# A recurrent attention layer with gated low-rank experts: twelve input tiles ahead, the weight product as one block, and exponentials moved to ScalarE

### What does this kernel compute?

```python
xn = layernorm(x)                                  # x: 16 x 2048 x 1024, no scale or shift
q = (xn @ W_q.T).reshape(B, S, 8, 64);  k = (xn @ W_k.T).reshape(B, S, 8, 64)
v = xn @ W_v.T
b = (q * k).sum(-1) / 8
a = -softplus((xn @ W_alpha_w.T + W_alpha_b).reshape(B, S, 8, 64)).sum(-1)
# per head h, in time order, kept in logs with signs:
#   ln_t = logaddexp(a_t + ln_{t-1}, b_t)
#   n_t  = exp(a_t) * n_{t-1} + exp(b_t) * v_t
#   y_t  = sum over h of n_t[h] / exp(ln_t[h])
s = y @ W_o.T
gating = softmax(xn @ router_w.T + router_b)
g = silu(xn @ base_w.T + base_b + 2 * sum_e gating_e * (xn @ lora_A) @ lora_B[e])
out = x + s * g
```

### Which lines change?

- Six head tiles instead of four are projected first, and x tiles 0 to 11 are loaded ahead: nine into three buffers each of `xb`, `pzb` and `area` (`xbuf`), and the last three into `xb` again; tiles 0 and 1 go on SyncE's queue, the others and all weights on GpSimd's in a new order.
- The product W_v W_o stands as one block behind the projections of ten tiles, in four PSUM banks instead of two; a common `schedule` orders the tiles, the product's blocks and the chains `c`.
- From tile 13 on, alpha's bias is started by a two-row matmul between the carry's matmuls (`mix`) on other rows of the array, instead of a 128-row matmul of its own.
- GpSimd only masks; ScalarE adds the exponent's offset as a bias, in eight exponentials of one head each.
- The head's transposes are issued later among the projections, a first activation loads a table early, `carry_weights` is split off `decays`, and in the drain the gates' softmax comes a step later and the chains' transposes after `base`.

```diff
 
-HEAD = 4
...
+    NXH = 12
...
+        def xbuf(i):
+            if 3 <= i < 6:
+                return pzb[:, (i - 3) * D:(i - 2) * D]
+            if 6 <= i < 9:
+                return area[:, (i - 3) * D:(i - 2) * D]
+            return xb[:, (i % 3) * D:(i % 3 + 1) * D]
...
         def al_bank(i):
-            return bank[0] if i == 0 else bank[5]
+            return bank[4] if i < HEAD and i % 2 == 0 else bank[5]
+
+        def al(i):
+            return q_sb if i < HEAD and i % 2 == 1 else al_sb
...
         def xT_bank(i):
-            return B1h if i < HEAD and i % 2 == 1 else B3h
+            return B1h if i < L and i % 2 == 1 else B3h
+
+        def rm_bank(i):
+            if i < HEAD:
+                return bank[(0, 6, 0, 6, 0, 7)[i]]
+            return bank[4] if i < L else bank[3]
+
+        def vo_bank(kb, hf):
+            return bank[6 * (kb % 2) + hf]
 
...
+        def schedule(n):
+            chain = {3: 2, 5: 3, 7: 4, 9: 5}
+            for i in range(L):
+                yield i, None, chain.get(i)
+            chain = {0: 6, 2: 7, 4: 8, 6: 9}
+            for kb in range(KCH):
+                yield None, kb, chain.get(kb)
+            for st in range(L, n):
+                yield st, None, st
+
+
+        def ln_tile(i):
+            t = {7: 10, 8: 11}.get(i) if i < L else i + 2
+            return t if t is not None and t < NS else None
+
+        def xT_tile(i):
+            t = {1: 8, 2: 9, 9: 10}.get(i) if i < L else i + 1
+            return t if t is not None and t < NS else None
...
-                if i >= 3:
-                    e.wait_ge(s_xn, i - 2)
-                e.dma_start(xb[:, (i % 3) * D:(i % 3 + 1) * D], dx[s, r, :]).then_inc(s_xhead[i % 3], 16)
-
-            load_x(0)
+                if i >= 9:
+                    e.wait_ge(s_xn, i - 8)
+                e.dma_start(xbuf(i), dx[s, r, :]).then_inc(s_xhead[i], 16)
...
+            e.memset(sg[:], 1.0).then_inc(s_const, 1)
             load_w("wq", dwq, wq_h, 0)
             load_w("wq", dwq, wq_h, 1)
-            load_x(1)
...
-            load_x(2)
+            for i in range(2, HEAD):
+                load_x(i)
             load_w("wk", dwk, wk_h, 0)
             load_w("wk", dwk, wk_h, 1)
...
-            load_x(3)
+            for i in range(HEAD, L):
+                load_x(i)
             load_w("wal", dwal, wal_h, 0)
+            load_w("wal", dwal, wal_h, 1)
...
+            for i in range(L, NXH):
+                load_x(i)
+
+            e.wait_ge(s_qsb, 1)
             load_w("wv", dwv, wv_h, 0)
-            load_x(6)
             load_w("wv", dwv, wv_h, 1)
+            e.wait_ge(s_qsb, HEAD)
+            load_w("wo", dwo, wo_h, 0)
+            load_w("wo", dwo, wo_h, 1)
...
-            def exponents(w):
+            def mask(w):
 
                 t = pzb[:, (w % 3) * D:(w % 3 + 1) * D].rearrange("p (t h) -> p t h", h=H)
-                b = (w // 2 % 2) * 120 + 32 * (w % 2)
-                e.wait_ge(s_bkc, w // 2 + 1)
                 e.wait_ge(s_pzb[w % 3], 16 * (w // 3 + 1))
-                e.tensor_tensor(t, t, bkc[:, b:b + 8].unsqueeze(1).to_broadcast([128, 128, H]),
-                                op=ALU.add).then_inc(s_arg, 1)
-                e.wait_ge(s_arg, w + 1)
                 e.affine_select(out=t, in_=t, compare_op=ALU.is_ge, fill=-1e30, base=0,
                                 pattern=[[1, 128], [0, H]], channel_multiplier=-1).then_inc(s_msk, 1)
...
+            for i, kb, c in schedule(NS + L + 1):
+                if i is not None and 0 <= i - L - 1 < NS - 1:
+                    out_add(i - L - 1)
+                if c is not None:
+                    if 0 <= c - 8 < NS:
+                        wst_round(c - 8)
+                    if c % 2 == 0 and 0 <= c // 2 - 2 < NP:
+                        state_weights(c // 2 - 2)
+                    if 0 <= c - 5 < NS:
+                        mask(c - 5)
+                    if c == 5:
+
+                        load_w("wb", dwb, wb_h, 0)
+                        load_w("wb", dwb, wb_h, 1)
 
...
             def alpha(i):
                 j = i - L
                 if i == 0:
-                    e.wait_ge(s_wab, 3)
+                    e.wait_ge(s_const, 6)
+                    e.wait_ge(s_wab, 8)
+                    e.wait_ge(s_qsb, HEAD)
                 elif i == 1:
                     e.wait_ge(s_prod, HEAD)
                 else:
-                    e.wait_ge(s_eal, i)
+                    e.wait_ge(s_eal, i - 1 if i < HEAD else i)
                 if j >= 1:
 
                     e.wait_ge(s_uhi, j)
-                e.matmul(al_bank(i)[:], ones_h[:], wab_h[:], start=True, stop=False)
+                if not beside_carry(i):
+                    e.matmul(al_bank(i)[:], ones_h[0:2, :], wab_h[0:2, :], start=True, stop=False)
                 proj(al_bank(i), i, wal_h, "wal", first=False).then_inc(s_al, 1)
+
+            def beside_carry(i):
+
+                return i - 1 - L >= 2
...
             def vo(kb):
 
                 for hf in range(2):
-                    if kb > 0:
-                        e.wait_ge((s_voa, s_vod)[hf], kb)
+
+                    if kb >= 2:
+                        e.wait_ge((s_voa, s_vod)[hf], kb - 1)
+                    elif kb == 1:
+                        e.wait_ge((s_qsb, s_prod)[hf], L)
                     elif hf == 0:
-                        e.wait_ge(s_eal, 1)
+                        e.wait_ge(s_lg, HEAD)
+                    else:
+                        e.wait_ge(s_xnt, L)
                     for m in range(8):
...
-                        ins = e.matmul(bank[hf][:],
+                        ins = e.matmul(vo_bank(kb, hf)[:],
...
+                if j + L + 1 < NS and beside_carry(j + L + 1):
+                    r = 32 * (1 - j % 2)
+                    e.wait_ge(s_uhi, j + 1)
+                    e.matmul(al_bank(j + L + 1)[:], ones_h[r:r + 2, :], wab_h[r:r + 2, :],
+                             start=True, stop=False)
...
             xT(0)
             for i in range(HEAD):
-                xT(i + 1)
+                if i == 0:
+                    xT(1)
                 q(i)
+                if 0 < i < HEAD - 1:
+                    xT(i + 1)
             for i in range(HEAD):
                 k(i)
-            for st in range(NS + L):
-                i, j = st, st - L
+                if i in (3, 5):
+                    xT(HEAD + i // 2 - 1)
+
+            def chains(c):
+                if c % 2 == 0 and 0 <= c // 2 - 2 < NP:
+                    gates(c // 2 - 2)
+                if c % 2 == 0 and 0 <= c // 2 - 1 < NP:
+                    ab_rows(c // 2 - 1)
+                if c % 2 == 1 and 0 <= c // 2 - 1 < NP:
+                    back(c // 2 - 1)
+
+            for i, kb, c in schedule(NS + L):
+                if kb is not None:
+                    vo(kb)
+                    if c is not None:
+                        chains(c)
+                    continue
+                j = i - L
                 if HEAD <= i < NS:
                     q(i)
-                    if i + 1 < NS:
-                        xT(i + 1)
+                if i >= HEAD and xT_tile(i) is not None:
+                    xT(xT_tile(i))
+                if HEAD <= i < NS:
                     k(i)
-                for kb in vo_blocks(st)[0:1]:
-                    vo(kb)
                 if i < NS:
                     alpha(i)
-
-                if st % 2 == 0 and 0 <= st // 2 - 2 < NP:
-                    gates(st // 2 - 2)
-                if st % 2 == 0 and 0 <= st // 2 - 1 < NP:
-                    ab_rows(st // 2 - 1)
-                if st % 2 == 1 and 0 <= st // 2 - 1 < NP:
-                    back(st // 2 - 1)
-                if i < NS and j < 0:
-                    rm(i)
-                for kb in vo_blocks(st)[1:2]:
-                    vo(kb)
+                if i < HEAD and xT_tile(i) is not None:
+                    xT(xT_tile(i))
+                if c is not None and i < NS:
+                    chains(c)
                 if j >= 0:
                     u(j)
-                    if i < NS:
-                        rm(i)
+                if i < NS:
+                    rm(i)
+                if j >= 0:
                     base(j)
+                if i >= NS:
+                    chains(c)
+                if j >= 0:
                     mix(j)
                     if j % 2 == 1 and j // 2 < NP - 1:
                         state(j // 2)
...
+            def carry_weights(p):
+                po = p % RP
+                if p >= RP:
+                    e.wait_ge(s_ncf, p - RP + 1)
+                e.wait_ge(s_pt, p + 1)
+                for r in (0, 64):
+                    e.activation(out=epr[r:r + 40, po:po + 1], in_=pt[:, 127:128],
+                                 func=AF.Exp).then_inc(s_ep, 1)
                 e.wait_ge(s_pz, p + 1)
                 if p >= RP:
                     e.wait_ge(s_s, 2 * (2 * (p - RP) + 1) + 2)
...
             def w_exp(w):
+
```

(195 more changed lines are left out.)

197 lines of the change are left out of this document (71 added, 126 removed).

### Where does the old version spend its time?

One profiled execution on the slowest core, in us unless ns is written; L12 is line 12 of the kernel. 1 busy time (PEld: TensorE's weight loads), 2 busy tenths in 40 slices (PEclk: granted clock), 3 DMA queues, 4 the chain that ended last, 5 costly groups with the idle time before them and its releaser, 6 DMA issues.

```text
span 575.3 us, 10598 instructions; the slowest of 8 cores (563.8 to 575.3 us)
## 1 busy us (share of the span) xinstructions
PE 521.9 (91%) x2824; PEld 239.5 (42%) x2824; DVE 386.7 (67%) x734; ACT 308.3 (54%) x544; POOL 250.6 (44%) x202
## 2 busy tenths in 40 slices
PE   0479789798999999999999999999999997899996
PEld 0234334353444444444444444444444443344442
DVE  1525675677778787888777777777777556546534
ACT  1232443434466767666766565656666656556521
POOL 5210104560355544444444445555555445487232
PEclk9969899798999999999999999999999999899999
DMA  7999597232434544444445554445333333353331
GB/s 150 216 209 194 124 193 195 82 111 81 139 112 140 149 128 122 137 141 143 143 117 147 148 148 148 147 144 150 113 110 111 111 111 111 110 147 148 128 130 73
DMA packets 25566, 78.49 MB, mean 136 GB/s; under 512 B 7074, under 2 KB 7202, under 8 KB 24740
## 3 DMA queue, kind: packets, MB, share of 16 engines
q1 hardware_dynamic: 22196, 62.60, 34.5%
q0 software_dynamic: 3312, 15.21, 13.5%
HBM read 70.33 MB, written 16.91 MB: 152 GB/s over the span
## 4 chain that ended last, share of the span: by engine, by line
PE 69%; DVE 9%; DMA 8%; issue 7%; ACT 4%; POOL 1%; DVEq 1%; ACTq 0%; SPq 0%; POOLq 0%
PE bank L336 24%; PE bank L415 20%; PE bank L432 12%; DMA xb<-x 4%; PE bank L392 3%; DMA pzs<-bkc 2%; DMA pzb<-pzs 2%; DVE pt L821 2%; PE bank L328 2%; PE bank L459 2%; DVE area L887 2%; PE bank L437 2%; PE bank L452 1%; PE bank L366 1%; PE bank L469 1%
## 5 line engine op out<-in xcount | busy, mean ns | idle before, releaser
L261 POOL TENSOR_TENSOR area<-area 128x1024 f32<-128x1024 f32 x31 | 73.1, 2358 | 201.6 <-DVE area L767 201.6
L432 PE MATMUL bank<-wb_h,xnt_h 128*128 128x512 bf16 x512 | 120.9, 379 | 0.0
L415 PE MATMUL bank<-wvo_h,xnt_h 128*128 128x512 bf16 x512 | 118.8, 385 | 0.3
L288 POOL TENSOR_TENSOR pzb<-pzb,bkc 128x1024 f32<-128x1024 f32 x32 | 75.3, 2355 | 13.3 <-DMA pzb<-pzs 13.3
L415 PEld LDWEIGHTS bank<-wvo_h,xnt_h 128*128 128x128 bf16 x512 | 50.2, 99 | 58.1 <-issue 6.1
L432 PEld LDWEIGHTS bank<-wb_h,xnt_h 128*128 128x128 bf16 x512 | 48.4, 98 | 55.3
L336 PE MATMUL bank<-wq_h,xnt_h 128*128 128x512 bf16 x256 | 65.0, 400 | 4.9 <-DVE area L887 4.9
L291 POOL TENSOR_SCALAR_AFFINE_SELECT pzb<-pzb 128x1024 f32<-128x1024 f32 x32 | 64.4, 2013 | 6.2 <-POOL pzb L288 6.2
L887 DVE TENSOR_TENSOR area<-bank,bbc 128x512 f32<-128x512 f32 x64 | 42.6, 683 | 32.0 <-PE bank L437 31.1
L336 PE MATMUL bank<-wk_h,xnt_h 128*128 128x512 bf16 x256 | 62.2, 389 | 0.0
L336 PE MATMUL bank<-wal_h,xnt_h 128*128 128x512 bf16 x256 | 60.5, 379 | 0.0
(11 more groups left out here) (112 smaller groups left out, 710.3 us busy)
## 6 DMA issues: line engine op xcount, KB each, us to landing
pzb<-pzs SPq DMA_DIRECT2D x32, 512.0 KB, 3.9
area<-x SPq DMA_DIRECT2D x32, 512.0 KB, 3.4
out<-area SPq DMA_DIRECT2D x31, 512.0 KB, 6.0
xb<-x SPq DMA_DIRECT2D x21, 512.0 KB, 5.6
xb<-x POOLq DMA_DIRECT2D x11, 512.0 KB, 10.9
wv_h<-wv POOLq DMA_DIRECT2D x2, 1024.0 KB, 18.2
wo_h<-wo POOLq DMA_DIRECT2D x2, 1024.0 KB, 17.5
wb_h<-wb POOLq DMA_DIRECT2D x2, 1024.0 KB, 13.0
```

The lines of the kernel that those rows point to most:

```text
L261: e.tensor_tensor(xr(j), xr(j), tb(j), op=ALU.add).then_inc(s_o, 1)
L288: e.tensor_tensor(t, t, bkc[:, b:b + 8].unsqueeze(1).to_broadcast([128, 128, H]), op=ALU.add).then_inc(s_arg, 1)
L415: ins = e.matmul(bank[4 + hf][:], xnt(j, kk), wvo_h[:, co:co + 512], start=(kk == 0), stop=(kk == KCH - 1))
L432: e.matmul(bank[6 + hf][:], xnt(j, kk), wb_h[:, co:co + 512], start=(kk == 0), stop=False)
```

### How long did it take before?

| What | Value |
|---|---|
| Time, median of 3 runs | 577.24 us (576.77 to 578.48) |
| Profiled execution, time and span | 576.84 us, 575.3 us |
| Spans of the cores | 563.8 to 575.3 us |
| TensorE (PE) busy | 521.9 us, 91% |
| VectorE (DVE) busy | 386.7 us, 67% |
| ScalarE (ACT) busy | 308.3 us, 54% |
| GpSimd (POOL) busy | 250.6 us, 44% |
| Chain that ended last | PE 69%, DVE 9%, DMA 8%, issue 7%, ACT 4% |

### What happened to the run time?

Faster: a run takes 5.0% less time than it did.

The kernel became faster: the ratio of the times is 0.9503 (95% interval 0.9458 to 0.9547), 548.8 us (548.09 and 549.46) against 577.24 us; the profiled execution took 548.09 us (before 576.84). The ratio leaves executions out in which one die ran at a lower clock.

A forecast was written before the change was run, and what follows sets the result against it. The prediction took TensorE, busy for 521.9 of 575.3 us, to bound the kernel. From 577 us it took 25 (head), 5 (drain) and 5 (bias), giving 542, or 543 us with new small waits; range 531 to 557 us.

The forecast's parts named there:

- 25 us in the head: Head: first matmul about 6 us earlier, some 12 us of later idling filled, about 7 us from the clock.
- 5 in the drain: Drain: gates evaluated a step apart and back transposes placed behind the base matmuls give about 5 us.
- 5 from the bias: Alpha's bias: nineteen matmuls moved beside the carry's, on other array rows, save 4 to 7 us; 5 taken.
- some 12 us of later idling filled: Head: TensorE's idle time after the first matmul shrinks by some 12 us, through early loads and six tiles projected first.
- The clock: Head: fewer gaps leave TensorE's clock high, which gives about 7 us back.
- the start (6 us for the first matmul): Head: with x tiles 0 and 1 on their own queue, the first matmul comes about 6 us earlier.
- from the 309 ns of a 40x128 activation, eight cost some 2.5 us: ScalarE: eight exponentials replacing one of 1050 ns cost some 2.5 us, so 46 us more work over 32.
- I charge nothing in the middle: Middle: ScalarE is busy for 54% of the span, so most of its 46 us more work hides; no charge.

### Why was the prediction right on the sum, and where its terms were off?

The forecast was 543 us (531 to 557), from 25 us in the head, 5 in the drain and 5 from the bias; measured were 548.8 us: 18.4 us in the head, 9.8 in the middle, 0.4 in the drain. The sum is in part luck: the 4.8 us that the middle gave beyond the bias's 5 stand in for the 4.6 that the drain did not give.

**The main cause is the head.** The first u matmul, which needs the finished product and ten projected tiles, starts at 134.3 us, not 152.7. Up to it TensorE idles 27.3 us where it idled 38.6 (sums over the trace's stretches of 20 us), and it works 107.0 us where it worked 114.1 for nearly the same matmuls. That is 11.3 + 7.1 = 18.4 us. The 7.1 us fit the clock: before, 20.5 us up to the first u were at half clock, each stretch of it beginning in a stop of TensorE of 0.7 to 4.9 us or shortly behind one, and TensorE was busy for 16.9 of them, work that at full clock would take 8.4 us less (an estimate); now none are. With the x tiles and weights loaded in the old order the first u starts at 150.4 us and the kernel takes 565.4 us; with only the first pairs' chains moved back ahead of the product, at 140.9 to 145.6 us and 560.0 us. On the median core either kernel's first u (149.5 and 144.4 us) is hardly earlier than in the kernel before, or later (144.5; 132.2 with both parts). So both are needed: x tiles early enough that VectorE never sits at one with other work behind it, and the short chains between engines beside the long blocks of the product. No run separates the six head tiles from four, the four PSUM banks or the early table load.

**The head's idle term was too large.** The step that failed was "some 12 us of later idling filled". The clock came out as forecast (7 us, measured 7.1), and so, nearly, did the start (6 us for the first matmul): the first projection starts at 13.5 us, not 20.9, with 7.4 us less idle time ahead of it, though the very first matmul, a transpose, starts only 2.6 us earlier. But later idling fell by only 3.9 us, from 19.5 to 15.6. The six projections that now stand first wait: the third x tile reaches VectorE only at 19.0 us, and the following tiles are normalised about 3 to 4 us apart while a projection takes 1.9. From 20 to 40 us TensorE works 11.68 us, where it worked 14.73. Issuing the transposes a tile earlier again moved the wait from ScalarE's copies to VectorE's normalisation and gained nothing (549.8 us).

**The middle gained twice what was forecast.** The bias was sized nearly right: 5 us taken, 4.1 by the trace (an estimate), as a 128-row matmul stood between its neighbours for 0.22 us and nineteen are gone, eighteen of them in the middle. What the forecast did not see are ten waits for the base product's eviction, 4.9 us, that ended with the change; about 1 us of the 9.8 stays unexplained. With both halves of that eviction put back to the end of VectorE's step, the middle took 302.6 us instead of 291.6 and the kernel 560.2 us: the early first half is what lets VectorE wait for ScalarE without stopping TensorE. The kernel before, which evicted both halves together but had the cheaper exponentials, lost only the 4.9 us; that the larger loss comes from the loaded ScalarE is likely, but no run shows it alone.

**The exponentials' price was too low, and was paid in the drain.** The step "from the 309 ns of a 40x128 activation, eight cost some 2.5 us" failed: one takes 517 ns and a tile 3.43 us, and ScalarE's busy time rose by 74.6 us, not 46. "I charge nothing in the middle" held: TensorE is busy for all of the 260 us from 140 to 400 us. In the drain they cost 5 us: with the addition back on GpSimd and one exponential per tile it took 102.0 us instead of 107.0. In the changed kernel ScalarE works without a pause from 461.1 to 472.8 us, on exponentials, evictions and table loads of 1.28 us; the gates' softmax comes late behind that, and its product then takes 2.07 us on VectorE, not 0.29, beside GpSimd's mask:

```profile
476.20 2.27 DVE L992 TENSOR_TENSOR gx_h<-gn_h,lg 128x128 bf16<-128x128 bf16 x2 [0.17 <-DVE gn_h L984]
```

```profile
476.21 1.99 POOL L327 TENSOR_SCALAR_AFFINE_SELECT pzb<-pzb 128x1024 f32<-128x1024 f32 x1
```

TensorE stops 2.6 us for it, and 3.4 us at half clock follow; with the addition back on GpSimd the longest such wait is 0.5 us, though one such product of the gates took 2.5 us there, and the clock stays full. So the drain's other changes are worth the 5 us that were forecast for it (107.4 to 102.0 us), and the exponentials take them back. In the middle the kernel with the addition on GpSimd lost 2.8 us, and in the head 2.7 (134.9 us for the first u, the median of the cores, against 132.2). The move of the exponentials is worth nothing in sum (549.0 us without it).

### What carries over to other kernels?

Fill the start of a pipeline with both halves of the remedy: bring the inputs in before an in-order engine reaches them, and lay the short chains beside long independent blocks; either alone left most of the head's gain behind (16 and 11 of 18.4 us lost). When work moves to an engine with room on average, price it from a row with the same operands and stride, and look for the stage where that engine has no room (here the drain). Before that, move what frees the bottleneck engine's buffers ahead of whatever waits for the newly loaded engine.

### What did the runs show of the hardware that was not expected?

- A 128x128 f32 exponential whose elements lie 32 bytes apart and whose bias is read from a column takes 517 ns, though a 40x128 one with such a bias on adjacent elements takes 400 ns and one without it 309 ns. The Trainium skill, "ScalarE: Activation LUTs", section "What ACT_TABLE_LOAD costs", gives about 280 ns + 0.833 ns per element with a bias from memory, which is 387 ns for 128 elements (an estimate from that page). The trace agrees for adjacent elements (400 ns); of the 117 ns more the page does not speak. The number of partitions is hardly the cause: a 128x128 activation on adjacent elements (a copy, without such a bias, run once) takes 302 ns, the 40x128 exponential without it 309. That leaves the stride as the likely cause, which no run tests alone.
- A matmul on two rows alone among full ones costs TensorE 0.42 us a step, more than the 0.22 us of a 128-row one; beside the carry's matmuls on other rows it costs nothing: the next matmul follows them after 0.32 us, with it and without it.
- VectorE's 40x128 scan takes 417 ns, but about 1.76 us where it starts just behind GpSimd's 128x1024 mask (1.99 us); it ends 0.2 us after the mask. That is the case with the addition on GpSimd, which makes the mask late, and not in the changed kernel. There the mask holds up other work instead: two 128x128 products of the gates took 2.07 us, against 0.29 in the median.
